# Two attention layers on Trainium2: the query and output projections as three passes of high and low parts

## The chip, the cores and the metric

One Trainium2 chip, and one of its cores. The metric is the device time of one execution in microseconds (us), taken as the median of several runs. TensorE (PE), VectorE (DVE), ScalarE (ACT), GpSimd (POOL) and SyncE (SP) each run their own instruction stream and wait for one another by semaphores.

## The reference, cut to what matters

`x` has 8 batches of 256 rows by 256 columns, and `ctx` has 8 batches of 77 rows. The program is four sublayers, each added to the residual with a tanh gate:

```
x = x + tanh(g0) * attention0(layernorm(x), ctx)
x = x + tanh(g1) * eight_experts(layernorm(x))
x = x + tanh(g2) * attention1(layernorm(x), ctx, ctx)
x = x + tanh(g3) * top2_of_7_experts_plus_shared(layernorm(x))

attention: q = X @ Wq + bq; k, v = ctx @ Wk + bk, ctx @ Wv + bv
           out = softmax(q k^T / 4) v   in 16 heads of 16, then out @ Wo + bo
```

The change concerns `X @ Wq` and `out @ Wo` in both attention layers, once for each of the 8 batches.

## The kernel before, in words

The host lays the inputs out and there is one launch. The order of every engine is written out by hand, and nothing is scheduled. The rows of `x` (`xs`, in the profile `residual`) stay on chip. The stages are attention 0 (0 to 154 us of the profile), the eight experts (to 253 us), attention 1 (to about 405 us) and the routed experts (to the end).

An attention layer is a pipeline over batches: `attention_step(layer, b, n)` exists once for each engine, and the steps 3 to 6 are a loop. The batch counter over both layers is g = b + 8*layer. Step b works on three batches at once: the scores of batch g, the weighted values of g-1, and the output projection and second norm of g-2, and it prepares the queries of g+1 and the first norm of g+2. On the engines one step is:

- PE, in order: `scores` of quarter 0 (L557), transposes of probabilities (L568), the transposes of the finished heads `out_transposes(g-2)` (L518, o_q), in layer 1 the router (L546), `weighted_values(g-1, 0)` (L577); scores 1, transposes, `norm_t(g+1)` (L518, xn), `project_out(g-2)` (L589); scores 2, transposes, `queries(g+1)` (L597); scores 3, transposes, `weighted_values(g-1, 1)` and `norm2_t(g-2)` (L518, the second norm's tile, which the profile also calls xn). Scores of quarter u wait until DVE has read quarter u-2.
- DVE, in order: `max_sub` of quarter 0 (L1306, L1310), `normalise_out(g-1, 0)` (L1317, L1319), in layer 1 `keep_logits` (L1339); `max_sub` 1, `norm_stats` of g+2 (L1242, L1247), `add_attention(g-2)` (L1327), `norm2_stats(g-2)` (L1242, L1247); `max_sub` 2, in layer 1 `centre2` (L1285), `max_sub` 3, `norm2(g-2)` (L1269 in layer 0, L1299 in layer 1), `norm(g+2)` (L1269), `normalise_out(g-1, 1)`.
- ACT moves tiles from PSUM to SBUF: `norm_t` gives `xn_t` (L959), `out_t` gives `o_t` (L996), `queries` gives `q_t` (L975); it takes the exponentials (L982) and copies probabilities (L989). In layer 0 it also makes the high part of one piece of the experts' weights in a step (L1035), and POOL the low part (L1809), after the exponential of quarter 2.
- SP issues the small DMAs that spread a batch's values into `v_blk` (L329), 16 in a step, each half after the weighted values that last read it.

The projections before are plain F32 matmuls of 256 columns, 4 for a call, each of which the profile shows as two records: `wa` (the four attention matrices of a layer) with `xn_t` or `o_t`, all F32. The experts' matmuls go otherwise already: `mm3` (L268 to L270) makes three F32R matmuls of a high and a low part (high*high, high*low, low*high) where the parts are made by a copy that rounds (high) and a subtraction (low).

## Time and profile before

| | |
|---|---|
| median of 3 runs | 904.31 us (904.05 to 904.94) |
| the profiled execution's own time | 904.48 us |
| its span, first to last instruction | 902.4 us |
| mean granted clock of TensorE | 0.994 |
| PE / DVE / ACT / POOL busy | 867.4 / 540.2 / 429.7 / 282.4 us |
| first score of steps 3 to 7, layer 0 | 55.31, 71.48, 88.16, 103.80, 119.43 us |
| first score of steps 3 to 7, layer 1 | 299.25, 315.50, 331.94, 348.19, 364.15 us |

A busy share says how long an engine had something in its pipe, not that it set the time. Matmuls overlap, so the distance between starts is the price of one, and not its duration. What ended the idle time before an instruction stands in square brackets in the timeline.

### The profile page before, as it was taken

The page shows a single profiled execution, that of the slowest core. Times are in us where ns is not written, and L with a number is a line of the kernel's source. Part 1 is how long each engine was busy: PE and PEld are TensorE (multiplying, and loading weights), DVE is VectorE, ACT ScalarE, POOL GpSimd, SP SyncE. Part 2 cuts the span into 40 slices and gives each one's busy share as a digit, 9 for nine tenths or more (in the row PEclk, how much of TensorE's full clock was granted, in tenths as well). Part 3 has the DMA queues.
Part 4 walks back from the last instruction along what each step waited for, and adds up shares of the span by engine and source line. Part 5 has one row for each costly group of instructions (what it writes and reads, how often), then busy time and mean ns, then how long its engine had stood idle before and what let it go on. Part 6 is the DMA issues. An engine that isn't in the chain of part 4 may idle for free.

```text
span 902.4 us, 17720 instructions
## 1 busy us (share of the span) xinstructions
PE 867.4 (96%) x5854; PEld 791.9 (88%) x5854; DVE 540.2 (60%) x1139; ACT 429.7 (48%) x938; POOL 282.4 (31%) x323
## 2 busy tenths in 40 slices
PE   8999999999969999996999999999999999999997
PEld 6777778999947887875988999999999999999986
DVE  5677774555568867649235463655647363645648
ACT  3556564777736655633125361634436261625431
POOL 6233423877755342035553002010110202020130
PEclk9999999999989999999999999999999999999999
DMA  5233327676610000011313242323322331323152
GB/s 200 65 102 121 116 70 273 209 220 216 183 41 7 6 6 6 7 47 58 106 54 93 58 127 67 117 62 93 91 67 74 87 119 51 116 79 100 58 180 103
DMA packets 74838, 86.94 MB, mean 96 GB/s; under 512 B 31188, under 2 KB 46962, under 8 KB 74668
## 3 DMA queue, kind: packets, MB, share of 16 engines
q1 hardware_dynamic: 70956, 79.86, 28.9%
q0 software_dynamic: 3552, 6.55, 2.2%
q8 instruction: 22, 0.36, 0.2%
q14 instruction: 20, 0.16, 0.1%
q10 hardware_dynamic: 288, 0.01, 0.0%
HBM read 64.08 MB, written 23.63 MB: 97 GB/s over the span
## 4 chain that ended last, share of the span: by engine, by line
PE 83%; SPq 7%; DVE 5%; issue 2%; ACT 2%; DMA 1%; POOL 0%; DVEq 0%; POOLq 0%; ACTq 0%
PE score L268 13%; PE score L270 13%; PE score L269 13%; PE bank_p L268 7%; PE bank_p L270 7%; PE bank_p L269 7%; PE bank L577 6%; SPq L329 5%; PE score L557 3%; PE bank_p L568 3%; PE bank L597 3%; PE bank L589 2%; PE bank L518 2%; PE bank L866 1%; DVE residual L1714 1%
## 5 line engine op out<-in xcount | busy, mean ns | idle before, releaser
L1110 ACT ACTIVATE silu<-score 128x366 f32<-128x366 f32 (+1 forms) x144 | 72.6, 504 | 285.4 <-PE score L270 285.4
L1466 DVE TENSOR_TENSOR prod<-silu,score 128x366 f32<-128x366 f32 (+1 forms) x144 | 82.0, 569 | 114.9 <-ACT silu L1110 114.9
L268 PE MATMUL score<-xe_hi,w_hi 128*128 128x366 f32 x448 | 149.1, 333 | 0.0
L270 PE MATMUL score<-xe_hi,w_lo 128*128 128x366 f32 x448 | 148.1, 331 | 0.0
L269 PE MATMUL score<-xe_lo,w_hi 128*128 128x366 f32 x448 | 148.1, 331 | 0.0
L1942 POOL DMA_INDIRECT slots_out<-yh,home_of x42 | 40.8, 972 | 336.6 <-DVE yh L1593 336.6
L268 PE MATMUL bank_p<-w_hi,hid_hi 128*122 128x256 f32 (+1 forms) x448 | 127.7, 285 | 3.5 <-issue 2.8
L270 PE MATMUL bank_p<-w_hi,hid_lo 128*122 128x256 f32 (+1 forms) x448 | 126.2, 282 | 0.0
L269 PE MATMUL bank_p<-w_lo,hid_hi 128*122 128x256 f32 (+1 forms) x448 | 126.2, 282 | 0.0
L1781 POOL TENSOR_TENSOR w_lo<-raw,w_hi 128x512 fp32r<-128x512 f32 x66 | 88.1, 1363 | 32.5 <-ACT w_hi L933 24.3
L268 PE MATMUL score<-act_hi,w_hi 128*128 (+2 forms) x256 | 86.8, 339 | 3.5 <-DVE prod L1466 3.5
L268 PEld LDWEIGHTS bank_p<-w_hi,hid_hi 128*122 128x122 f32 (+1 forms) x448 | 83.3, 186 | 4.8 <-issue 3.1
L270 PE MATMUL score<-act_hi,w_lo 128*128 (+2 forms) x256 | 86.0, 336 | 0.0
L269 PE MATMUL score<-act_lo,w_hi 128*128 (+2 forms) x256 | 85.9, 335 | 0.0
L268 PEld LDWEIGHTS score<-xe_hi,w_hi 128*128 128x128 f32 x448 | 84.5, 189 | 0.2 <-issue 0.2
L270 PEld LDWEIGHTS score<-xe_hi,w_lo 128*128 128x128 f32 x448 | 84.6, 189 | 0.0
L269 PEld LDWEIGHTS score<-xe_lo,w_hi 128*128 128x128 f32 x448 | 84.5, 189 | 0.0
L269 PEld LDWEIGHTS bank_p<-w_lo,hid_hi 128*122 128x122 f32 (+1 forms) x448 | 83.4, 186 | 0.1
L270 PEld LDWEIGHTS bank_p<-w_hi,hid_lo 128*122 128x122 f32 (+1 forms) x448 | 83.3, 186 | 0.0
L577 PE MATMUL bank<-v_blk,prob_t 128*128 128x136 f32 x640 | 80.4, 281 | 2.8 <-DMA v_blk<-values 2.0
L577 PEld LDWEIGHTS bank<-v_blk,prob_t 128*128 128x128 f32 x640 | 76.4, 190 | 4.1 <-issue 2.4
L989 ACT ACTIVATE prob_t<-bank_p 128x384 f32<-128x384 f32 (+1 forms) x128 | 48.7, 434 | 58.6 <-PE bank_p L568 58.5
(202 smaller groups left out, 1778.7 us busy)
## 6 DMA issues: line engine op xcount, KB each, us to landing
raw<-w_second_d SPq DMA_DIRECT2D x108, 256.0 KB, 2.7
raw<-w_first_d SPq DMA_DIRECT2D x72, 256.0 KB, 3.3
slot_rows<-yh SPq DMA_DIRECT2D x8, 771.0 KB, 3.8
yh<-slot_rows SPq DMA_DIRECT2D x8, 674.6 KB
v_blk<-values SPq DMA_DIRECT2D x256, 5.0 KB, 2.0
slots_out<-yh SPq DMA_DIRECT2D x8, 512.0 KB, 4.7
wa<-attn_w_d SPq DMA_DIRECT2D x8, 256.0 KB, 4.3
yh<-slots_out SPq DMA_DIRECT2D x4, 512.0 KB, 7.7
```

Of the source, the lines that this page charges most:

```text
L268: nc.tensor.matmul(o, a_hi, b_hi, start=start, stop=False)
L269: nc.tensor.matmul(o, a_hi, b_lo, start=False, stop=False)
L270: return nc.tensor.matmul(o, a_lo, b_hi, start=False, stop=stop)
L329: sp.dma_start(v_blk[h:P:HT, dt * PT:(dt + 1) * PT, h * HD:(h + 1) * HD], v_g[:, at:at + HD].rearrange("(t k) d -> k t d", t=PT)).then_inc ...
L557: last = nc.tensor.matmul(score[u % 2][:, hg * 512:hg * 512 + KC], q_t[rows, par, dt, qt * P:(qt + 1) * P], kb[rows, par, dt, :], start=Tr ...
L568: last = nc.tensor.transpose(bank_p[grp][:, i * P:(i + 1) * P], prob[u][:, j * P:(j + 1) * P], ident[:])
L577: last = nc.tensor.matmul(bank[1][:, qt * VW:(qt + 1) * VW], prob_t[:, dt * PT + j, qt * P:(qt + 1) * P], v_blk[:, dt * PT + j, :], start= ...
L989: nc.scalar.activation(prob_t[:, at:at + n, qt * P:(qt + 1) * P], bank_p[grp][:, 0:n * P].rearrange("p (j n) -> p j n", j=n), ACT.Copy).th ...
L1110: nc.scalar.activation(silu[0:rows_n, buf, 0:width], src, ACT.Silu).then_inc(silu_done, 1)
L1466: nc.vector.tensor_tensor(prod[0:rows_n, buf, 0:width], silu[0:rows_n, buf, 0:width], up, ALU.mult).then_inc(gu_free, 1)
L1781: return nc.gpsimd.tensor_tensor(w_lo[:, at, :], raw[:, slot_f, :], w_hi[:, at, :].bitcast(F32), ALU.subtract)
L1942: nc.gpsimd.indirect_dma_start(out=ye, out_offset=bass.IndirectOffsetOnAxis(ap=home_of[:, e, j:j + 1], axis=0), in_=y_out[:, j, :], in_off ...
```

## The change

Both projections become `mm3` calls, 12 F32R matmuls of 256 columns where there were 4 in F32. The high parts of the weights are made by ACT once a layer (`matrix_high`, two of them), the low parts by DVE (`matrix_low`). `xn_t` and `o_t` become F32R, so that the ACT copy that was there gives the high part; the low part is a new DVE instruction for the queries (`xn_low`, one of 512 elements for a batch) and two for the output (`o_low`, 2 of 256), both read the bank of PSUM that ACT read. The parts lie in slots of `w_hi`, `w_lo` and `act_lo` that the attention doesn't need. PE waits for the low parts (`xnl_ready`, `ol_ready`) where it waited for the high ones, `norm_t(g+1)` too, which overwrites the bank that `o_low` reads.

```diff
-        xn_t = sb("xn_t", [P, KT, S])
+        xn_t = sb("xn_t", [P, KT, S], F32R)
-        o_t = sb("o_t", [P, KT, S])
+        o_t = sb("o_t", [P, KT, S], F32R)
+        xn_lo = act_lo[:, :, (B - 2) * S:(B - 1) * S]
+        o_lo = act_lo[:, :, (B - 1) * S:]
...
             def project_out(g, o):
-                pe.wait_ge(ot_ready, g + 1)
+                pe.wait_ge(ol_ready, g + 1)
...
-                        last = nc.tensor.matmul(o[:, qt * D:(qt + 1) * D], o_t[:, dt, qt * P:(qt + 1) * P],
-                                                wa[:, dt, O, :], start=dt == 0, stop=dt == KT - 1)
+                        q = slice(qt * P, (qt + 1) * P)
+                        last = mm3(o[:, qt * D:(qt + 1) * D], o_t[:, dt, q], o_lo[:, dt, q],
+                                   by_rows(w_hi, O_SLOT)[:, dt, :], by_rows(w_lo, O_SLOT)[:, dt, :], dt == 0, dt == KT - 1)
...
             def queries(g):
-                pe.wait_ge(xnt_ready, g + 1)
+                pe.wait_ge(xnl_ready, g + 1)
...
-                        last = nc.tensor.matmul(bank[0][:, dt * S:(dt + 1) * S], wa[:, kt, Q, dt * P:(dt + 1) * P],
-                                                xn_t[:, kt, :], start=kt == 0, stop=kt == KT - 1)
+                        d = slice(dt * P, (dt + 1) * P)
+                        last = mm3(bank[0][:, dt * S:(dt + 1) * S], by_rows(w_hi, Q_SLOT)[:, kt, d], by_rows(w_lo, Q_SLOT)[:, kt, d],
+                                   xn_t[:, kt, :], xn_lo[:, kt, :], kt == 0, kt == KT - 1)
...
                 if two:
-                    pe.wait_ge(ot_ready, g - 1)
+                    pe.wait_ge(ol_ready, g - 1)
                 if not final_step:
                     norm_t(g + 1)
...
+            def matrix_high(layer, w, slot, loaded, high):
+                act.wait_ge(loaded, 16 * (layer + 1))
+                nc.scalar.activation(by_rows(w_hi, slot), wa[:, :, w, :], ACT.Copy).then_inc(high, 1)
...
+            def matrix_low(layer, w, slot, high, done):
+                dve.wait_ge(high, layer + 1)
+                nc.vector.tensor_tensor(by_rows(w_lo, slot), wa[:, :, w, :], by_rows(w_hi, slot).bitcast(F32), ALU.subtract).then_inc(done, 1)
+
+            def xn_low(g):
+
+                dve.wait_ge(xnt_ready, g + 1)
+                nc.vector.tensor_tensor(xn_lo, bank[0][:].rearrange("p (k s) -> p k s", k=KT), xn_t[:].bitcast(F32), ALU.subtract).then_inc(xnl_ready, 1)
+
+            def o_low(layer, g):
+
+                dve.wait_ge(ot_ready, g + 1)
+                for dt in range(KT):
+                    last = nc.vector.scalar_tensor_tensor(out=o_lo[:, dt, :], in0=bank[0][:, dt * S:(dt + 1) * S], scalar=bias_cols[:, layer, 2, dt:dt + 1],
+                                                          in1=o_t[:, dt, :].bitcast(F32), op0=ALU.add, op1=ALU.subtract)
+                last.then_inc(ol_ready, 1)
...
                     keep_logits(b - 3, bank[1][:, HALVES * VW:])
+                if two:
+                    o_low(layer, g - 2)
                 max_sub(g, 1, start)
                 if start:
                     scale_rows()
+                if n == 0:
+                    matrix_low(layer, O, O_SLOT, wo_high, wo_low)
                 if ahead:
                     norm_stats(layer, b + 2, False)
+                if not final_step:
+                    xn_low(g + 1)
                 if two:
                     add_attention(layer, b - 2, g - 2, bank[1])
...
+                if final_step:
+                    o_low(layer, g - 1)
...
                 norm_stats(layer, 0, layer == 0)
+                matrix_low(layer, Q, Q_SLOT, wq_high, wq_low)
                 norm(layer, 0, layer == 0)
+                xn_low(B * layer)
...
                     normalise_out(g, 1)
+                    o_low(layer, g)
                     for t in hid0_hi + hid0_lo:
...
                 if layer == 1:
+                    o_low(layer, g)
                     centre2(B - 2, g - 1)
```

The order of DVE in the loop of layer 0 (steps 3 to 6), from the weighted values to the second norm's statistics. Here `stats` and `mv` are the first norm's of g+2, and `prob_77` is quarter 1. Before:

```order
L1317 RECIPROCAL recip<-bank 128x16
L1319 TENSOR_TENSOR o_q<-bank,recip 128x2x128
L1304 REGISTER_ALU
L1306 TENSOR_REDUCE mx<-score 128x8
L1309 REGISTER_ALU
L1310 TENSOR_TENSOR prob_77<-score,mx 128x2x77x4
```

and, after the statistics of g+2:

```order
L1247 BN_AGGR mv<-stats 128x2 x2
L1327 ISA
L1327 SCALAR_TENSOR_TENSOR residual<-bank,tanh_gate,residual 128x512
```

The same places in the changed program:

```order
L1346 RECIPROCAL recip<-bank 128x16
L1348 TENSOR_TENSOR o_q<-bank,recip 128x2x128
L1297 SCALAR_TENSOR_TENSOR act_lo<-bank,bias_cols,o_t 128x256 x2
L1333 REGISTER_ALU
L1335 TENSOR_REDUCE mx<-score 128x8
L1338 REGISTER_ALU
L1339 TENSOR_TENSOR prob_77<-score,mx 128x2x77x4
```

```order
L1259 BN_AGGR mv<-stats 128x2 x2
L1291 TENSOR_TENSOR act_lo<-bank,xn_t 128x2x256
L1356 ISA
L1356 SCALAR_TENSOR_TENSOR residual<-bank,tanh_gate,residual 128x512
```

`o_low` (L1297) stands between the heads' normalisation and `max_sub` of quarter 1, and `xn_low` (L1291) between the statistics of g+2 and `add_attention`; nothing else has moved.

## Rows read from the trace of the kernel before

**Rows 1.** The page, part 1: busy time, share of the span, instructions.
```profile
PE 867.4 (96%) x5854; PEld 791.9 (88%) x5854; DVE 540.2 (60%) x1139; ACT 429.7 (48%) x938; POOL 282.4 (31%) x323
```
**Rows 2.** Windows, two steps: stretch, length, PE, PEld, DVE, ACT, POOL busy, clock, DMA.
```profile
88.16:103.80 15.64, 15.26 (x105) 12.15 (x105) 12.26 (x29) 9.19 (x20) 6.86 (x9) 1.00 0.26 89
299.25:315.50 16.25, 16.15 (x113) 13.04 (x112) 12.31 (x33) 9.36 (x20) 6.72 (x9) 1.00 0.06 7
```
**Rows 3.** Timeline of PE in step 5 of layer 0: start us, us, what.
```profile
97.24 1.89 PE L597 MATMUL bank<-xn_t,wa 128*128 128x256 f32 x8
99.06 0.79 PE L557 MATMUL score<-kb,q_t 64*128 64x308 f32 x4
...
103.24 0.63 PE L518 MATMUL bank<-ident,xn 128*128 128x128 f32 x4 [0.38 <-DVE xn L1269]
```
**Rows 4.** Timeline of DVE in the same step.
```profile
92.44 0.26 DVE L1317 RECIPROCAL recip<-bank 128x16 f32<-128x16 f32 x1 [1.71 <-PE bank L577]
...
96.16 0.75 DVE L1327 SCALAR_TENSOR_TENSOR residual<-bank,tanh_gate,residual 128x512 f32 x1 [0.31 <-PE bank L589]
...
99.90 0.80 DVE L1306 TENSOR_REDUCE mx<-score 128x8 f32<-128x616 f32 x1 [0.30 <-PE score L557]
...
101.45 2.29 DVE L1269 TENSOR_SCALAR xn<-residual,mv,rstd 128x256 f32 x4
```
**Rows 5.** Timeline of POOL in the same step.
```profile
101.34 1.27 POOL L1809 TENSOR_TENSOR w_lo<-raw,w_hi 128x512 fp32r<-128x512 f32 x1 [2.31 <-ACT w_hi L1035]
```
**Rows 6.** Timeline of DVE in step 3 of layer 1.
```profile
304.42 0.26 DVE L1317 RECIPROCAL recip<-bank 128x16 f32<-128x16 f32 x1 [2.61 <-PE bank L577]
...
308.13 0.75 DVE L1327 SCALAR_TENSOR_TENSOR residual<-bank,tanh_gate,residual 128x512 f32 x1 [0.30 <-PE bank L589]
...
313.93 0.87 DVE L1299 SCALAR_TENSOR_TENSOR xn<-xn,rstd,row 128x256 f32<-128x256 f32 x2
...
320.68 0.26 DVE L1317 RECIPROCAL recip<-bank 128x16 f32<-128x16 f32 x1 [2.60 <-PE bank L577]
```
**Rows 7.** Timeline of PE in the same step.
```profile
314.94 0.63 PE L518 MATMUL bank<-ident,xn 128*128 128x128 f32 x4
```
**Rows 8.** Groups of DVE by line, 14 to 420 us: busy, mean ns, idle before.
```profile
L1327 DVE SCALAR_TENSOR_TENSOR residual<-bank,tanh_gate,residual 128x512 f32<-128x512 f32 (+1 forms) x14 | 10.5, 751 | 9.4 <-PE bank L589 9.4
L1285 DVE SCALAR_TENSOR_TENSOR xn<-residual,mv,row 128x256 f32<-128x256 f32 x16 | 7.0, 477 | 0.1
```
**Rows 9.** Timeline of DVE, two single instructions of 512 elements.
```profile
153.61 0.69 DVE L1455 TENSOR_TENSOR act_lo<-bank,act_hi 128x512 fp32r<-128x512 f32 x1 [1.63 <-ACT act_hi L1099]
...
253.44 0.69 DVE L1405 TENSOR_TENSOR residual<-residual,yh 128x512 f32<-128x512 f32 x1
```
**Rows 10.** Windows, 20 us in the first experts.
```profile
160.00:180.00 20.00, 20.00 (x171) 20.00 (x170) 12.10 (x27) 15.78 (x40) 17.40 (x14) 1.00 0.75 226
```
**Rows 11.** Timeline of PE, first queries of either layer.
```profile
10.37 1.97 PE L597 MATMUL bank<-xn_t,wa 128*128 128x256 f32 x8 [1.02 <-ACT xn_t L959]
...
259.14 3.78 PE L597 MATMUL bank<-xn_t,wa 128*128 128x256 f32 x8 [0.69 <-ACT xn_t L959]
```
**Rows 12.** Timeline of PE in step 0 of layer 1.
```profile
267.78 1.89 PE L597 MATMUL bank<-xn_t,wa 128*128 128x256 f32 x8
```
**Rows 13.** Timeline of DVE in step 0 of layer 1.
```profile
267.77 0.74 DVE L1242 BATCH_NORM_STATS2 stats<-residual 128x6 f32<-128x256 f32 x2
...
268.71 0.77 DVE L1306 TENSOR_REDUCE mx<-score 128x8 f32<-128x616 f32 x1
```
**Rows 14.** Timeline of PE in the tail of layer 0.
```profile
134.46 2.56 PE L577 MATMUL bank<-v_blk,prob_t 128*128 128x136 f32 x20 [1.03 <-DMA v_blk<-values]
...
145.38 1.99 PE L589 MATMUL bank<-wa,o_t 128*128 128x256 f32 x8
```
**Rows 15.** Timeline of DVE in the tail of layer 0 and of layer 1.
```profile
143.79 0.27 DVE L1433 MEMSET hid_hi_even<- 64x256 f32 x1
...
396.91 0.75 DVE L1327 SCALAR_TENSOR_TENSOR residual<-bank,tanh_gate,residual 128x512 f32<-128x512 f32 x1 [1.23 <-PE bank L589]
```

More of the change, by code:

```diff
@@ L54 @@
 HC = CAP // 2
+Q_SLOT, O_SLOT = 8, 9
 EPS = 1e-5
@@ L177, in flamingo_program, with by_rows @@
         end_ffn = place[0]
+        xn_lo = act_lo[:, :, (B - 2) * S:(B - 1) * S]
+        o_lo = act_lo[:, :, (B - 1) * S:]
+        def by_rows(w, slot):
+            return w[:, slot, :].rearrange("p (k n) -> p k n", k=KT)
         yh_rows = yh[:].rearrange("p t n -> p (t n)")
@@ L217, in flamingo_program @@
         h_step = sem("h_step")
+        wq_high, wq_low, wo_high, wo_low, xnl_ready, ol_ready = (
+            sem(n) for n in ("wq_high", "wq_low", "wo_high", "wo_low", "xnl_ready", "ol_ready"))
         logit_psum, logit_done = sem("logit_psum"), sem("logit_done")
@@ L646, in attention_step @@
                     pe.wait_ge(kt_ready, 1)
-                if layer == 0 and n == 1:
-                    pe.wait_ge(wa_in, 16)
+                if n == 1:
+                    pe.wait_ge(wo_low, layer + 1)
                 if some:
@@ L691, in attention @@
                     keys(1, 0, key_bank(1, 0)).then_inc(k_first, 1)
-                else:
-                    pe.wait_ge(wq_in, 32)
-                    pe.wait_ge(wa_in, 32)
-                    pe.wait_ge(x_new, B)
                 norm_t(B * layer)
-                if layer == 0:
-                    pe.wait_ge(wq_in, 16)
+                pe.wait_ge(wq_low, layer + 1)
                 queries(B * layer)
@@ L724, in attention @@
                     values(1, 0, banks[5])
-                pe.wait_ge(ot_ready, g)
+                pe.wait_ge(ol_ready, g)
                 norm2_t(g - 2)
@@ L1056, in attention @@
                 warm_up(ACT.Exp)
+                matrix_high(layer, Q, Q_SLOT, wq_in, wq_high)
                 if layer == 0:
@@ L1062, in attention @@
                     first_keys(1)
+                matrix_high(layer, O, O_SLOT, wa_in, wo_high)
                 if layer == 1:
```

## The prediction

> **What bounds the kernel now.** The page comes first: PE is busy for 96% of the span [rows 1], and so a cheaper matmul looks like time saved. That share is an average over stages, so I read the stretch that the change touches, two windows of one step [rows 2]. PE is busy for 15.26 of 15.64 us and for 16.15 of 16.25, DVE for 12.26 and 12.31. By these sums PE is the bound and DVE has over 3 us to spare in a step. The timelines say otherwise, and they are what the reader should look at.
>
> In layer 0 PE sat idle 0.38 us before the transposes of the second norm, until DVE's `norm2` (L1269) was done [rows 3]. DVE in turn sat idle 1.71 us before the reciprocal L1317, until PE's weighted values were done [rows 4]. These two waits close a ring that runs once in a step. DVE goes from the reciprocal at 92.44 to the end of `norm2`: the four L1269 take from 101.45 to 103.74, the last two (`norm`) come at a pitch of about 0.33, so `norm2` ends near 103.09. That is 10.65 us of DVE. PE goes from 103.24 through scores 0, transposes and weighted values to the next reciprocal at 108.08 (one period of 15.64 after 92.44), 4.84 us. With 0.15 for the handover the ring is 15.64, which is the step. DVE's spare time lies in the part of the ring that PE owns.
>
> In layer 1 the ring is as tight: reciprocal at 304.42, `norm2` (L1299) ends at 314.80, PE starts its transposes at 314.94, next reciprocal at 320.68 [rows 6, 7]. That is 10.38 + 0.14 + 5.74 = 16.26, and the steps lie 16.25 to 16.44 apart. PE shows no idle time there: both engines are at the limit together. Inside DVE's part there is little idle: 0.31 before `add_attention` (PE's projection) and 0.30 before `max_sub` 3 (PE's scores) in layer 0 [rows 4], 0.30 before `add_attention` in layer 1 [rows 6].
>
> **The change part by part.**
>
> *PE, cheaper.* A call of the queries now takes from 97.24 to 99.06, where the next scores start, 1.82 us [rows 3]; less the 0.09 that any change of group costs, 1.73. In the experts 171 F32R matmuls of about the same 256 columns start in 20 us, 0.117 each [rows 10], so 12 take 1.40. Each call gains 0.33, a step 0.66, and 32 calls (16 queries, 16 outputs) 10.6 us of PE. Neither call lies in PE's part of the ring (103.24 to 108.08): in the steps this gain is off the path, and I cost it at nothing there.
>
> *`xn_low`, one for a batch.* The same form, PSUM and SBUF in, 512 elements of F32R out, takes 0.69 [rows 9]; with its gap 0.70.
>
> *`o_low`, two instructions of 256 elements for a batch.* No row has this form. One such instruction of 512 elements with PSUM in takes 0.75 [rows 8], which bounds the pair from below; two of 256 at 0.477 with no overlap [rows 8] bound it from above, 0.95. Pairs of L1299 take 0.87 [rows 6], the nearest row, and I take that. The Trainium skill (VectorE: DVE Perf Modes, section on the TRN2 errata) gives VectorE 120 cycles and one per element at 0.96 GHz where the source is PSUM. An estimate from it is 0.66 for `xn_low` and 0.78 for `o_low`, and the sum below would be 2 us smaller by it; row 9's 0.69 stands above it, and I keep the rows.
>
> Both lie inside DVE's part of the ring, `o_low` right behind the heads' normalisation and `xn_low` right before `add_attention`. The 1.71 and 2.6 us in which DVE is idle come before `o_low`'s place and don't take it in. What the 1.57 us displaces is idle time further on. In layer 1 the 0.30 before `add_attention` goes: 1.57 - 0.30 = **1.27 a step**. In layer 0 the 0.31 goes and so does most of the 0.30 before `max_sub` 3, where the exponential of quarter 2, with the w_hi and w_lo of the experts' piece behind it, also starts earlier against DVE: 1.57 - 0.61 = **0.95 a step**. The waits that PE now has on `xnl_ready` and `ol_ready` delay it by some tenths (`norm_t(g+1)` stands behind `o_low`, and the queries behind `xn_low`). Behind them stand scores 2 and 3, which DVE needs only 2 us later: they stay hidden, and PE's 0.66 pays for them.
>
> *The sum over the steps.* Steps 3 to 6: 4 x 0.95 + 4 x 1.27 = 8.9. Step 2 of either layer has the same order: 0.95 + 1.27 = 2.2. Against it go about 0.3 for waits on `v_blk` in layer 0 that a longer step covers.
>
> *Steps 0 and 1.* There is no `o_low`, but the queries wait on `xn_low`, which stands behind the statistics. Where PE came to the queries with DVE just done, that costs 0.70 - 0.33 = 0.37: step 1 of each layer and the start of layer 0, where PE already waits for `xn_t` [rows 11], 1.1 in all. `matrix_low` of Wo comes in step 0 as well. In layer 0 DVE has idle time there. In layer 1 it has not: the queries start at 267.78 while DVE does its statistics until 268.71 [rows 12, 13]. Now `matrix_low` (0.69, as L1405 [rows 9]), the statistics 0.94 and `xn_low` 0.70 follow the subtraction's end at 267.85, so the queries start near 270.2, 2.4 later, and take 0.33 less: +2.1. The scores and q_t of step 1 follow them.
>
> *The start of layer 1.* `matrix_high` and `matrix_low` of Wq fit while POOL makes the rstd. Then `xn_low` delays the queries by 0.7; they take 3.78 us there at the lower clock [rows 11], and a fifth of that is saved: 0.
>
> *The tails.* In step 7 of layer 0 PE stood 1.03 us for the v_blk DMAs [rows 14]. SP gets ahead of a step in which PE waits on DVE, so about 0.9 of it goes. `project_out` of batch 6 gains 0.33. Then `o_low` of batch 7 makes DVE wait for `o_t`, in front of four memsets of 0.27 and `norm2` [rows 15], and `add_attention` of the last batch comes 0.76 later than it did: -0.9 - 0.33 + 0.76 = -0.5. In layer 1 DVE stands for `o_t` before `centre2`; the output projection (ready for `add_attention` at 396.91 [rows 15]) and the norm behind it move by 0.8, with 0.15 from step 7 and -0.33 from batch 6: +0.6.
>
> ACT gets four copies in all, at places where it waits; SP's and POOL's orders don't change.
>
> **Sum:** 8.9 + 2.2 - 0.3 + 1.1 + 2.1 + 0 - 0.5 + 0.6 = 14.1 us. The profiled execution took 904.48 of its own time (span 902.4), 0.17 above the median shown, so the forecast is 904.3 + 14 = **918**. The bounds of `o_low` (0.75 and 0.95) move it by -1.7 and +1.1 over 14 batches.
>
> **The rivals.**
>
> *PE was the bound after all, and the change is faster.* For it: 96% busy, and no idle of PE in layer 1. The place is the ring itself: it would have to open, with `norm2` earlier than PE needs it by more than 1.57 - 0.66 us a step. Then all 32 x 0.33 us come off: 904.3 - 10.6 = 894. Against it: the 0.38 us of idle, and DVE's end 0.14 before PE's start.
>
> *The two cancel.* DVE's extra work is half hidden (PE's later waits take idle of DVE that I don't see) and PE's gain comes back in starts and tails: 904, within 0.2% (1.8 us, about what a measurement can tell from no change).
>
> *POOL lets go.* The first L1269 of the 101.45 group starts inside POOL's w_lo (101.34, 1.27 long [rows 5]) and the four take 2.29 for what takes 1.4 by the pitch. If the shift brings DVE there first, the 0.85 is not paid in five steps of layer 0: 918 - 4 = 914. The Trainium skill (SBUF — State Buffer, section Who interferes with whom) says that VectorE in such a mode and GpSimd exclude each other for a whole instruction and the first to come holds the ports. By it everything hangs on who starts first, and since w_lo hangs on the exponential of the quarter that DVE did before, both move together. That is why I don't forecast it.
>
> *Dearer than the rows.* The new instructions or handovers cost a tenth more each, the DMA waits grow, or three passes with three weight loads don't reach 0.117: 925.
>
> **How the numbers follow.** My forecast gets 0.73, POOL's case 0.09, the dearer one 0.10, the cancelling 0.03, the faster 0.05. The range goes from 911, under POOL's case with the low `o_low`, to 924. Faster by over 0.2%: 0.05. Within: 0.03. Slower: 0.92.
>
> **What would show it.** DVE in the steps near 90% busy, with no idle before L1327's and `max_sub` 3's successors; PE idle over 1 us before the second norm's transposes in every step from 2 to 6, given to DVE's `norm2`; steps of about 16.6 us in layer 0 and 17.5 in layer 1; 12 matmuls in 1.4 us; `o_low` as a pair near 0.87, `xn_low` near 0.69. The experts' stages keep their lengths. I am wrong if PE has no such idle time and the steps are shorter than 15.6 and 16.25.

## The result, and the profile after

| | before | changed |
|---|---|---|
| median of 4 runs | 904.18 us (903.57 to 904.94) | 918.2 us (917.34 to 919.49) |
| ratio | | 1.0153, 95% interval 1.0136 to 1.017 |
| profiled execution, its span | 904.48, 902.4 us | 917.9, 915.9 us |
| mean granted clock of TensorE | 0.994 | 0.987 |

The kernel is 14.0 us slower, 1.5%; the forecast was 918. The total is right. How it is made up is partly wrong, and this section and those behind it take it apart. The lines of the helpers have moved: `add_attention` is L1356 (was L1327), the reciprocal L1346, layer 0's `norm2` L1281, layer 1's L1328, `xn_low` L1291, `o_low` L1297, PE's transposes L527, the three passes L277 to L279.

The page of the changed kernel, part 1, beside [rows 1]: PE has 2.1 us less work in a longer span, DVE 23 us more.
```profile
PE 865.3 (94%) x5982; PEld 796.0 (87%) x5982; DVE 563.2 (61%) x1191; ACT 434.1 (47%) x942; POOL 283.3 (31%) x323
```
Windows of the changed kernel (columns as in [rows 2]): the same two steps, then step 0 of layer 1.
```profile
89.74:105.81 16.07, 14.86 (x112) 12.21 (x112) 13.35 (x32) 9.44 (x20) 6.87 (x9) 1.00 0.25 87
307.42:324.62 17.20, 15.75 (x122) 13.10 (x121) 13.61 (x36) 9.59 (x20) 6.73 (x9) 1.00 0.06 6
266.72:278.05 11.33, 9.47 (x42) 6.33 (x42) 7.84 (x14) 4.71 (x10) 5.05 (x7) 0.69 0.07 7
```
PE's busy time in a step fell by 0.40 in both layers, DVE's rose by 1.1 and 1.3, and the step grew by 0.43 and 0.95. The timelines show the ring (the closed chain of work and waits through PE and DVE that runs once in a step). DVE in step 5 of layer 0, against [rows 4]:
```profile
94.02 0.26 DVE L1346 RECIPROCAL recip<-bank 128x16 f32<-128x16 f32 x1 [1.71 <-PE bank L586]
...
94.65 0.87 DVE L1297 SCALAR_TENSOR_TENSOR act_lo<-bank,bias_cols,o_t 128x256 fp32r<-128x256 f32 x2
95.43 0.79 DVE L1335 TENSOR_REDUCE mx<-score 128x8 f32<-128x616 f32 x1
...
98.02 0.66 DVE L1291 TENSOR_TENSOR act_lo<-bank,xn_t 128x512 fp32r<-128x512 f32 x1
98.59 0.74 DVE L1356 SCALAR_TENSOR_TENSOR residual<-bank,tanh_gate,residual 128x512 f32 x1
...
101.94 0.79 DVE L1335 TENSOR_REDUCE mx<-score 128x8 f32<-128x616 f32 x1
...
103.48 2.28 DVE L1281 TENSOR_SCALAR xn<-residual,mv,rstd 128x256 f32 x4
```
PE in the same step, against [rows 3]:
```profile
95.65 0.65 PE L527 MATMUL bank<-ident,xn 128*128 128x128 f32 x4 [0.25 <-DVE act_lo L1297]
...
98.37 0.77 PE L577 MATMUL bank_p<-ident,prob 128*128 128x128 f32 x5
98.89 0.36 PE L277 MATMUL bank<-xn_t,w_hi 128*128 128x256 f32 x1
...
100.49 0.79 PE L566 MATMUL score<-kb,q_t 64*128 64x308 f32 x4
...
105.25 0.63 PE L527 MATMUL bank<-ident,xn 128*128 128x128 f32 x4 [0.96 <-DVE xn L1281]
```
The two idle times of 0.31 and 0.30 inside DVE's part are gone: no bracket stands behind 98.59 and 101.94. PE now waits 0.96 for `norm2`, where it waited 0.38. The queries run from 98.89 to 100.49, 1.60 where they took 1.82. The transposes ahead of them also hand over sooner: the queries start 0.52 behind them (98.37), and before the change 0.60:
```profile
96.64 0.77 PE L568 MATMUL bank_p<-ident,prob 128*128 128x128 f32 x5
```
So a call gains 0.22 + 0.08 = 0.30, close to the 0.33 of the forecast. The long wait before the reciprocal is as long as it was, 1.71: none of the new work went there.

DVE in step 3 of layer 1, against [rows 6]:
```profile
312.59 0.26 DVE L1346 RECIPROCAL recip<-bank 128x16 f32<-128x16 f32 x1 [2.61 <-PE bank L586]
...
313.30 0.87 DVE L1297 SCALAR_TENSOR_TENSOR act_lo<-bank,bias_cols,o_t 128x256 fp32r<-128x256 f32 x2
314.08 0.79 DVE L1335 TENSOR_REDUCE mx<-score 128x8 f32<-128x616 f32 x1
...
323.04 0.87 DVE L1328 SCALAR_TENSOR_TENSOR xn<-xn,rstd,row 128x256 f32<-128x256 f32 x2
```
PE's waits from 307 to 375 us (us in total, times, longest). In the kernel before the same view of these steps is empty; its windows leave PE 0.10 us of idle in step 3 (16.15 of 16.25 [rows 2]), and the timeline has it in front of the second norm's transposes (weighted values from 312.36 for 2.48, transposes at 314.94), too short to be listed as a wait.
```profile
PE bank L527 <- DVE xn L1328: 4.2, 4, 1.1
PE bank L527 <- DVE act_lo L1297: 1.3, 4, 0.3
```

The shift of each stretch, changed less before, from the starts of the same matmuls in the two traces, beside what the prediction gave it:

| stretch | forecast | measured |
|---|---|---|
| start of layer 0 (to the first scores) | +0.4 | +0.82 |
| layer 0: steps 0 and 1 / step 2 | +0.4 / +0.95 | +0.11 / +0.90 |
| layer 0: steps 3 to 6 | +3.5 | +0.04 |
| layer 0: step 7 and tail | -0.5 | +0.95 |
| experts / start of layer 1 | 0 / 0 | +0.08 / -0.03 |
| layer 1: step 0 | +2.1 | +4.16 |
| layer 1: step 1 / step 2 | +0.4 / +1.27 | +0.29 / +0.85 |
| layer 1: steps 3 to 6 | +5.1 | +3.07 |
| layer 1: step 7 and tail | +0.6 | +0.86 |
| routing / 84 us behind it / rest | 0 | +0.20 / +1.21 / +0.05 |
| sum | 14.1 | 13.56 |

Steps 2 to 6 were forecast 6.0 too dear, all else 5.4 too cheap.

Of the signs that the prediction named, the busy share of DVE did not come: 83% (13.35 of 16.07) and 79% (13.61 of 17.20) where it said near 90%. PE's wait for `norm2` is 0.96 in step 5 of layer 0 and up to 1.1 elsewhere in steps 3 to 5 of both layers, but 0.4 or less in step 6. The steps are 16.07 and 17.20 for about 16.6 and 17.5.

### The profile page after: what moved, and what is told of

The parts are those of the page before. It is cut to its first block, busy times and chain, and to the rows that moved or that the text cites. A ratio compares the mean times of both kernels' runs of the same rounds, so it can differ in the third digit from the quotient of the medians.

```text
span 915.9 us, 18031 instructions
## 1 busy us (share of the span) xinstructions
PE 865.3 (94%) x5982; PEld 796.0 (87%) x5982; DVE 563.2 (61%) x1191; ACT 434.1 (47%) x942; POOL 283.3 (31%) x323
## 4 chain that ended last, share of the span: by engine, by line
PE 77%; DVE 11%; issue 4%; SPq 3%; ACT 2%; DMA 1%; DVEq 0%; POOL 0%; ACTq 0%; POOLq 0%
PE score L277 13%; PE score L279 13%; PE score L278 13%; PE bank_p L277 7%; PE bank_p L279 7%; PE bank_p L278 7%; PE bank L586 5%; SPq L338 3%; DVE mx L1335 2%; PE score L566 2%; PE bank L527 2%; PE bank_p L577 2%; PE bank L277 2%; PE bank L278 1%; PE bank L279 1%
## 5 line engine op out<-in xcount | busy, mean ns | idle before, releaser
L277 PE MATMUL score<-xe_hi,w_hi 128*128 128x366 f32 x448 | 149.3, 333 | 0.0
L279 PE MATMUL score<-xe_hi,w_lo 128*128 128x366 f32 x448 | 148.3, 331 | 0.0
L277 PE MATMUL bank_p<-w_hi,hid_hi 128*122 128x256 f32 (+1 forms) x448 | 128.5, 287 | 3.5 <-issue 2.8
L279 PE MATMUL bank_p<-w_hi,hid_lo 128*122 128x256 f32 (+1 forms) x448 | 126.8, 283 | 0.0
L277 PE MATMUL score<-act_hi,w_hi 128*128 (+2 forms) x256 | 86.7, 339 | 3.7 <-DVE prod L1507 3.7
L277 PEld LDWEIGHTS bank_p<-w_hi,hid_hi 128*122 128x122 f32 (+1 forms) x448 | 84.0, 187 | 4.8 <-issue 3.1
L279 PE MATMUL score<-act_hi,w_lo 128*128 (+2 forms) x256 | 86.1, 336 | 0.0
L277 PEld LDWEIGHTS score<-xe_hi,w_hi 128*128 128x128 f32 x448 | 84.6, 189 | 0.2 <-issue 0.2
L279 PEld LDWEIGHTS score<-xe_hi,w_lo 128*128 128x128 f32 x448 | 84.7, 189 | 0.0
L279 PEld LDWEIGHTS bank_p<-w_hi,hid_lo 128*122 128x122 f32 (+1 forms) x448 | 84.0, 188 | 0.0
L1515 DVE TENSOR_TENSOR hid_lo<-prod,hid_hi 128x366 fp32r<-128x366 f32 (+1 forms) x136 | 76.2, 560 | 0.5 <-ACT hid_hi L1172 0.3
```

What stands on the lines that cost most here:

```text
L277: nc.tensor.matmul(o, a_hi, b_hi, start=start, stop=False)
L279: return nc.tensor.matmul(o, a_lo, b_hi, start=False, stop=stop)
L1515: nc.vector.tensor_tensor(lo, prod[0:rows_n, buf, 0:hi.shape[-1]], hi.bitcast(F32), ALU.subtract).then_inc(hid_ready, 1)
```

## The experiments

The table has the lengths of some steps (from one start of scores 0 to the next, in the profiled run) for all kernels, us. Ratios are to runs of the kernel before on the same chip, whose medians were 904.2 for the changed kernel, 905.0 for the first four runs below, 905.4 for the next four and 905.7 for the last two.

| kernel | time | ratio, 95% interval | L0 step 5, 6 | L1 step 0, 1 | L1 step 3, 6 |
|---|---|---|---|---|---|
| before | 904.2 | | 15.64, 15.63 | 7.17, 13.17 | 16.25, 15.96 |
| changed | 918.2 | 1.0153 (1.0136 to 1.0170) | 16.07, 15.49 | 11.33, 13.46 | 17.20, 16.15 |
| no low operands | 899.4 | 0.9940 (0.9922 to 0.9958) | 14.90, 14.92 | 7.22, 13.32 | 15.93, 15.61 |
| DVE's work only | 921.2 | 1.0186 (1.0163 to 1.0209) | 16.10, 16.10 | 10.13, 14.14 | 17.20, 16.51 |
| queries only | 908.8 | 1.0035 (1.0022 to 1.0048) | 15.40, 15.33 | 9.22, 13.84 | 16.43, 15.92 |
| outputs only | 911.1 | 1.0074 (1.0051 to 1.0097) | 15.78, 15.79 | 8.25, 13.21 | 16.66, 16.19 |
| o_low early | 911.3 | 1.0064 (1.0042 to 1.0087) | 15.40, 15.02 | 9.84, 13.82 | 16.43, 15.61 |
| split of Wo late | 917.9 | 1.0147 (1.0128 to 1.0167) | 16.08, 15.49 | 8.61, 14.59 | 17.19, 16.15 |
| before, stats early | 904.1 | 0.9994 (0.9980 to 1.0007) | 15.63, 15.63 | 8.27, 13.17 | 16.25, 15.96 |
| all moved | 908.1 | 1.0034 (1.0019 to 1.0050) | 15.01, 15.02 | 9.24, 14.60 | 15.93, 15.60 |
| three passes in the steps only | 902.5 | 0.9962 (0.9947 to 0.9976) | 15.03, 15.04 | 8.45, 13.16 | 15.95, 15.62 |
| no low operands, stats early | 900.1 | 0.9937 (0.9918 to 0.9957) | 15.00, 14.90 | 7.89, 13.25 | 15.93, 15.60 |

### The matmuls alone, and DVE's work alone

Without the low operands (the calls of `xn_low` and `o_low` go too, and PE waits on `xnt_ready` and `ot_ready`). The high operand stands in the low one's place, so the product of the high parts is added twice and the kernel's result is not the reference's. It is a measure of time only; from the routing on, its stages keep the lengths of before within 0.1 us:
```diff
-                                   xn_t[:, kt, :], xn_lo[:, kt, :], kt == 0, kt == KT - 1)
+                                   xn_t[:, kt, :], xn_t[:, kt, :], kt == 0, kt == KT - 1)
```


> The third pass multiplies the high part again where the low part of the operand stood, so xn_low and o_low of VectorE (and PE's waits on them) are gone, and the low part of the operands is left out of the result; the three passes, and the split of the weights, stay. Theory (the ring through DVE sets the steps, and PE's cheaper calls lie off it): 903, steps 3 to 6 at 15.6 to 16.7 us in layer 0 and 16.0 to 16.4 in layer 1 as before the change, with a few tenths each won in starts and tails. Rival (PE is the bound, DVE's work hid the gain): 894 or below, with steps shorter by 0.5 us or more.

DVE's work only, with the matmuls of before (the same edit for the output projection):
```diff
-                        last = mm3(bank[0][:, dt * S:(dt + 1) * S], by_rows(w_hi, Q_SLOT)[:, kt, d], by_rows(w_lo, Q_SLOT)[:, kt, d],
-                                   xn_t[:, kt, :], xn_lo[:, kt, :], kt == 0, kt == KT - 1)
+                        last = nc.tensor.matmul(bank[0][:, dt * S:(dt + 1) * S], wa[:, kt, Q, dt * P:(dt + 1) * P],
+                                                xn_t[:, kt, :], start=kt == 0, stop=kt == KT - 1)
```


> All of the change but the matmuls: ACT's copies and DVE's subtractions are made and waited for, and the queries and output projections are again single F32 matmuls (so the low parts of the operands are zeros that nobody reads). Theory (the ring through DVE): the steps keep the lengths of the changed kernel (16.1 to 16.4 in layer 0, 17.2 in layer 1), and only starts, tails and layer 1's step 0 grow by some tenths each: 920. Rival (PE's 0.33 us a call is on the path and pays for part of DVE's work): 32 calls x 0.3 = 10 us more than the changed kernel, 928.

The second came as the ring says: steps 3 to 5 are those of the changed kernel within 0.1, so in them PE's cheaper calls are worth nothing: in layer 0's step 5 PE waits 0.37 for `norm2` here and 0.96 in the changed kernel, and the 0.6 that two calls save becomes waiting. They count in step 6, which has no `norm_stats` (15.49 against 16.10, 16.15 against 16.51), and at the edges. The first did not. It is 5.6 us faster than before, where I expected 1.3: steps 3 to 6 got shorter by 0.5 to 0.7 in layer 0 and by 0.3 to 0.4 in layer 1. Windows of it, a step 5 and a step 3:
```profile
85.99:100.89 14.90, 14.53 (x112) 12.14 (x112) 12.16 (x29) 9.22 (x20) 6.87 (x9) 1.00 0.28 94
296.68:312.61 15.93, 15.52 (x121) 13.12 (x120) 12.33 (x33) 9.37 (x20) 6.73 (x9) 1.00 0.06 7
```
Its waits of PE, one from 100 to 160 us and one from 283 to 362:
```profile
PE bank L586 <- DMA v_blk<-values: 1.8, 1, 1.8
...
PE bank L527 <- DVE xn L1328: 1.4, 3, 0.5
```
So before the change PE's calls were on the path of every step: the 0.74 of layer 0's step 5 is two calls at 0.36 each, the 0.32 of layer 1's step 3 one call at 0.31 (1.54 and 1.59 us to the next group for 1.82, and 0.08 ahead of it). The rival that had PE as the bound was right that the calls counted, though not about the size: not 10.6 but 5.6 us. In the tail of layer 0 the profiled run gave 2.4 back. PE came earlier to the `v_blk` DMAs and waited 1.81 for them (1.03 before [rows 14]), and then ran the weighted values at half clock, 4.22 us for 2.56:
```profile
131.30 4.22 PE L586 MATMUL bank<-v_blk,prob_t 128*128 128x136 f32 x20 [1.81 <-DMA v_blk<-values]
```
The two don't add up to the change: by the ratios, DVE's work costs 16.8 and the matmuls save 5.4, which makes 11.4, and the change costs 13.8. That some of PE's gain is lost because DVE is in front is seen in steps 3 to 5; the 2.4 us are no sharp size for it, since each of the three ratios is known to about 2 us.

### One half of the change at a time

Queries only: `o_low` and the split of Wo go, the projection is a single matmul again. Outputs only: the reverse.
```diff
-                if two:
-                    o_low(layer, g - 2)
```


> Only the queries in three passes: xn_low stays, o_low and the split of Wo are gone. Theory (ring): xn_low takes in the 0.30 us of idle before add_attention, so layer 1's steps 2 to 5 grow by 0.2 to 0.35 us each and layer 0's by less than 0.2; layer 1's step 0 by some 2 us (the queries still wait for xn_low, but no split of Wo stands before it); both tails 0. Sum about +4.5: 908.5. Rival (both parts cost in proportion to their DVE time, 0.66 of 1.42 us in a step): +6.5, 911.

```diff
-                if not final_step:
-                    xn_low(g + 1)
```


> Only the output projections in three passes: o_low and the split of Wo stay, xn_low is gone. Theory (ring): layer 1's steps 2 to 5 grow by 0.45 each (0.76 less 0.30 of displaced idle), layer 0's by less than 0.2, the tails by 0.9 each, the stretch of low clock behind layer 1 by up to 1.2, layer 1's step 0 by nearly nothing since its queries wait for no DVE work: about +5.5, 909.7. Rival (in proportion to DVE time, 0.76 of 1.42): +7.5, 911.7, step 0 included.

By the ratios 3.2 and 6.7 us, together 3.9 less than the 13.8 of both. Part of it is that the idle 0.30 of layer 1 can be filled only once in a step. Layer 1's steps grew by 0.18 and 0.41, which sizes the terms: a ring of 16.25 less 0.30 of idle is 15.95; with `xn_low` it is 16.43 (+0.48), with `o_low` 16.66 (+0.71), with both 17.20 (+1.25). Another part is layer 1's step 0, +4.16 in the changed kernel and +2.05 and +1.08 here, where the clock has a share (see below). In layer 0 the queries alone make the step shorter (15.40 for 15.64), the outputs alone longer (15.78). The profiled run of the queries alone had two more stretches of half clock in layer 0 (one of them in step 2, which took 19.4), and lies 4 us above the median of its runs; the steps quoted ran at full clock.

### What set the step before: a second ring

The kernel before with one call moved:
```diff
                 max_sub(g, 0, start)
+                if ahead and two:
+                    norm_stats(layer, b + 2, False)
...
-                if ahead:
+                if ahead and not two:
                     norm_stats(layer, b + 2, False)
```


> The kernel before, with norm_stats of batch b + 2 moved from behind max_sub 1 to behind max_sub 0, into DVE's idle time, from step 2 on. Theory (ring, and PE close behind it): DVE's part of the ring falls by 1.0 us, and then PE is the bound with 15.3 us of work in a step of layer 0 and 16.15 in one of layer 1: steps near 15.3 and 16.1 to 16.2, 902 to 903. Rival (PE's own work set the step all along, DVE's waits follow it): no change, 904.5.

Nothing moved, within 0.2%. DVE of this kernel in step 3 of layer 1:
```profile
305.82 0.26 DVE L1317 RECIPROCAL recip<-bank 128x16 f32<-128x16 f32 x1 [1.64 <-PE bank L577]
...
309.53 0.75 DVE L1327 SCALAR_TENSOR_TENSOR residual<-bank,tanh_gate,residual 128x512 f32 x1 [1.25 <-PE bank L589]
...
315.32 0.87 DVE L1299 SCALAR_TENSOR_TENSOR xn<-xn,rstd,row 128x256 f32<-128x256 f32 x2
```
The reciprocal comes 0.97 sooner behind DVE's previous work than before (idle 1.64 for 2.61), and `add_attention` comes 3.71 behind the reciprocal, as before (304.42 to 308.13 [rows 6]): its wait for PE's projection grew from 0.30 to 1.25. So the ring that I read, from the reciprocal to `norm2`, had slack, and it had exactly the idle 0.30 of it. The ring that was closed starts at `add_attention`: 309.53 to the end of `norm2` at 316.19 is 6.66 of DVE, 0.15 of handover, and PE from its transposes of the second norm through scores 0 and 1 to the end of the projection takes the other 9.44 of 16.25. The projection lies in it, `norm_stats`, `xn_low` and `o_low` don't. In layer 0 the queries lie in it too, through scores 3 and the 0.30 of idle before `max_sub` 3. The run without low operands bears this out: layer 0's step lost two calls, layer 1's one. In layer 1 PE's own work is only 0.10 short of this ring before the change, and the two can be told apart only with the cheaper calls: there PE's busy time fell by 0.63 (16.15 to 15.52) and the step by 0.32, as the ring has it.

The run without low operands, with the same move of `norm_stats`:

> The run without low operands (their low part is left out of the result), and in addition norm_stats moved behind max_sub 0, which takes 1.0 us out of DVE's way between the reciprocal and norm2. Without that move its steps were 14.9 in layer 0 and 15.9 in layer 1. Theory now (those floors are PE's own work: DVE has at least 0.3 to 0.6 us of slack there): steps unchanged within 0.1, 899.4. Rival (DVE's part of the ring, 15.03 and 15.95 by the rows of before less their idle time, is the floor): steps shorten by up to 0.4 a step, 896.5.

900.1 against 899.4, and the same steps: the floors of 14.9 and 15.93 are not DVE's first ring. They are not PE's work either, as I had put it, since PE is busy for 15.52 of 15.93 and still waits 0.4 for `norm2`. They are the second ring with a cheaper projection.

### The places of DVE's work

`o_low` moved into idle time:
```diff
                 max_sub(g, 0, start)
+                if two:
+                    o_low(layer, g - 2)
                 if some:
                     normalise_out(g - 1, 0)
```


> The changed kernel with one call moved: o_low of batch g - 2 stands behind max_sub 0, before the reciprocal, where DVE is idle for 1.7 us (layer 0) and 2.6 us (layer 1) and o_t is ready 1.4 us before the reciprocal. Theory (only DVE work between the reciprocal and norm2 counts): steps 2 to 5 shorten to those of the run with the queries alone, 15.4 to 15.7 in layer 0 and 16.43 in layer 1, 0.67 and 0.77 less than in the changed kernel: 918.2 - 4 x 0.67 - 4 x 0.77 = 912.4. Rival (DVE's added work or PE's wait for o_low costs wherever it stands): 918, unchanged.

As expected, step by step: 15.40 and 16.43, the very lengths of the kernel without `o_low`. The same 0.87 us of DVE cost 0.67 and 0.77 a step in one place and nothing in the other.

The split of Wo (`matrix_low`) moved behind `norm` at the end of step 0:
```diff
-                if n == 0:
-                    matrix_low(layer, O, O_SLOT, wo_high, wo_low)
                 if ahead:
                     norm_stats(layer, b + 2, False)
...
                 if ahead:
                     norm(layer, b + 2, False)
+                if n == 0:
+                    matrix_low(layer, O, O_SLOT, wo_high, wo_low)
```


> The changed kernel with one call moved: matrix_low of Wo stands at the end of step 0 instead of before its statistics. Theory (in layer 1's step 0 it stands on the way to the queries, PE's pause gets longer by it, and with the pause the stretch at half clock): step 0 of layer 1 falls from 11.33 to the 9.2 of the run without the split of Wo, more than the 0.69 that the instruction takes: 916. Rival (only its own duration counts): 10.6 for the step, 917.5.

Step 0 of layer 1 fell by 2.7, but most of that is the clock. `xn_low` starts 4.87 us behind the first scores for 6.07: 0.60 of the 1.20 is the split, and 0.60 comes from the first scores, which ran at full clock here and at half clock in the changed kernel (DVE's `max_sub` 0 starts 0.84 behind them for 1.44). The queries and the scores behind them ran at full clock too, which is the other 1.5. So the move is worth 0.6 in this step, as the rival had it. And it did not take away PE's pause: 1.48 us before the queries. Step 1 grew by 1.1 in either layer: DVE runs late into step 1, and PE there (layer 1) waited 1.5 us for `xn_low` where it had waited 0.7. In the profile 1.6 us are left of it in layer 1, in the medians 0.3, which is no difference. Neither theory had the growth of step 1.

All moved: `o_low` and `norm_stats` early and the split late by the edits above, and in the tails:
```diff
-                    o_low(layer, g)
                     for t in hid0_hi + hid0_lo:
                         last = nc.vector.memset(t[64:P, 0, :].bitcast(F32), 0.0)
                     last.then_inc(tail_zero, 1)
+                    o_low(layer, g)
...
-                    o_low(layer, g)
                     centre2(B - 2, g - 1)
+                    o_low(layer, g)
```


> The changed kernel with o_low and norm_stats behind max_sub 0 (both in DVE's idle time), matrix_low of Wo at the end of step 0, and in the tails o_low behind the memsets (layer 0) and behind centre2 (layer 1). Theory: DVE's part of the ring falls below PE's work, which the cheaper calls have cut to 14.6 (layer 0) and 15.5 (layer 1): steps of 14.8 to 15.0 and of 15.5 to 15.7, step 0 of layer 1 near 9.2; 918.2 - 4 x 1.3 - 4 x 1.6 - 2.1 - 1 = 903.5, or less by 1 to 2 where steps 6 gain too. Rival (PE's calls of three passes bring nothing even with DVE out of the way, or the waits move elsewhere): at least 908.

DVE of it in step 3 of layer 1, and PE where the step ends:
```profile
306.22 0.84 DVE L1297 SCALAR_TENSOR_TENSOR act_lo<-bank,bias_cols,o_t 128x256 fp32r<-128x256 f32 x2
307.94 0.26 DVE L1346 RECIPROCAL recip<-bank 128x16 f32<-128x16 f32 x1 [0.89 <-PE bank L586]
...
311.33 0.75 DVE L1356 SCALAR_TENSOR_TENSOR residual<-bank,tanh_gate,residual 128x512 f32 x1 [0.21 <-PE bank L279]
...
317.13 0.87 DVE L1328 SCALAR_TENSOR_TENSOR xn<-xn,rstd,row 128x256 f32<-128x256 f32 x2
```
```profile
318.14 0.63 PE L527 MATMUL bank<-ident,xn 128*128 128x128 f32 x4 [0.39 <-DVE xn L1328]
```
The steps reached their floors, 15.01 and 15.93 (those without low operands, 14.9 to 15.0 and 15.93), with all of DVE's new work in them. From `add_attention` to `norm2` it is 6.67 as before, and PE's part is 9.12 for 9.44. The total missed by 4.6 us, at the edges: steps 1 (14.60 for 13.17 in layer 1, 13.91 for 13.01 in layer 0), step 0 of layer 1, and both tails, 1.2 and 1.6 longer than before the change.

### Three passes in the steps only

Queries of batches 3 to 7 and projections of batches 0 to 4 in three passes, all others as before; `o_low` and `norm_stats` behind `max_sub` 0, the splits in idle stretches of DVE (in step 1, and at layer 1's start for Wq). The rounded operands have places of their own, in parts of act_hi that are free then.
```diff
+                split = n is None or 2 <= n <= B - 2
...
-                    project_out(g - 2, bank[1])
+                    project_out(g - 2, bank[1], layer if split else None)
...
-                    queries(g + 1)
+                    queries(g + 1, layer if split else None)
```


> Three passes only where DVE can give the low parts without standing in the way: the queries of batches 3 to 7 and the output projections of batches 0 to 4 of each layer (steps 2 to 6). Starts, steps 0 and 1, step 7 and both tails keep the single F32 matmuls of the kernel before; o_low and norm_stats stand behind max_sub 0, the splits of Wq and Wo in idle stretches of DVE. The steps should be those of the run with all four moved, 15.0 in layer 0 and 15.9 in layer 1, and the edges those of the kernel before. Theory (the new waits cost only at the edges, and in the steps PE's own work is now the bound): layer 0 wins 2.2 in steps 2 to 6 and gives 1.0 back in step 7, where PE waits longer for the v_blk DMAs, layer 1 wins 1.6: 904.5 - 2.8 = 901.7, 0.3% faster than before. Rival (the handovers cost in the steps too, or the edges grow by the splits): 904 to 906, no gain.

902.5 (901.7 was expected) against 905.7: 0.38% faster than before, 0.24 to 0.53. The steps stand at the floors, step 1 of layer 1 at 13.16. This is the one version that keeps every low part it needs and beats both kernels, and it shows where the change lost: not in the three passes, but in where DVE made their low parts and in their use at the edges.

## Why the prediction was right, and where it was not

**What bounded the kernel before.** I said the ring from the reciprocal to `norm2`, and PE together with it in layer 1. It was the other one, from `add_attention` to the projection, and mine, less its idle time, was 0.3 us (layer 1) or 0.6 us (layer 0) shorter. The arithmetic survived, because I took these idle times off the 1.57 us: that is the slack of my ring against the real one. With DVE's additions my ring becomes the longer, and the steps are its length. Had the change been the matmuls alone, the forecast by my ring, no gain in the steps, would have been wrong by about 4 us, as the expectation of that run was. The rows had a sign of it: idle time inside DVE's part, each time for PE, meant that another path through PE ended last there.

**The gain on PE, "off the path, nothing".** Right for steps 3 to 5 of the changed kernel (the run with DVE's work only has the same steps), wrong for step 6 and for the kernel before. Its size was nearly right: 0.30 a call for 0.33, of which 0.22 lies between the call and the next scores and 0.08 ahead of the call.

**The terms of the steps, 0.95 and 1.27.** Measured 0.43 in step 5 of layer 0 and 0.95 in layer 1. Each instruction took what was forecast (0.87 for the pair, 0.66 for 0.69), but costs less than it takes: the reciprocal to `max_sub` 1 went from 0.73 to 1.41 and 1.49, so `o_low` costs 0.68 and 0.76, and `xn_low`, whose successor starts 0.57 behind it, 0.5 to 0.6. I had added a gap where neighbours overlap by about 0.1. The estimates from the Trainium skill (VectorE: DVE Perf Modes, section on the TRN2 errata) were 0.66 and 0.78: `xn_low` took 0.66, as by the page, and the pair 0.87, more than by it. In step 5 of layer 0 the account is +0.68 and +0.49, less 0.31 before `add_attention` and 0.38 before `max_sub` 3 (the 0.30 of idle, and 0.08 by which the two now overlap): +0.48, and 0.43 were measured. The four steps there came to +0.04, -0.29, +0.43 and -0.14, for 0.95 each less 0.3: step 4 no longer has its wait of 0.46 for `v_blk`, step 3 was 0.5 longer than my ring before the change already, and step 6 has no `norm_stats`, so that the first ring has 1.0 us of room there and PE's saving counts. The forecast counts it as a step like the others, in both layers (+0.19 measured in layer 1).

**Layer 1's step 0, +2.1.** Measured +4.16. PE in the changed kernel:
```profile
270.12 0.83 PE L566 MATMUL score<-kb,q_t 64*128 64x308 f32 x4
...
273.51 0.48 PE L277 MATMUL bank<-xn_t,w_hi 128*128 128x256 f32 x1 [1.86 <-DVE act_lo L1291]
273.78 0.42 PE L278 MATMUL bank<-act_lo,w_hi 128*128 128x256 f32 x1
...
276.26 1.16 PE L566 MATMUL score<-kb,q_t 64*128 64x308 f32 x4
```
The chain through the split of Wo, the statistics and `xn_low` is there, and PE waits 1.86 us for it as forecast. But the queries then run at half clock, 0.215 apart, 2.75 us for the 1.6 that they take at full clock, and so did the first scores of the step, before the wait. I had priced both at full clock. The kernel with `o_low` early has the same instructions in this step and took 9.84 for it, with the first scores at half clock too and the queries at full clock:
```profile
274.04 0.39 PE L277 MATMUL bank<-xn_t,w_hi 128*128 128x256 f32 x1 [1.48 <-DVE act_lo L1291]
...
275.66 0.79 PE L566 MATMUL score<-kb,q_t 64*128 64x308 f32 x4
```
In both the queries start 6.8 behind the first scores; the 1.5 between 11.33 and 9.84 is the clock behind that. Another 0.6 is the first scores at half clock (`max_sub` 0 comes 1.44 behind them for 0.83 before). What is left of the 4.16 is 2.05, so the chain was priced rightly, and the missing term was the clock.

**The tails, -0.5 and +0.6.** Measured +0.95 and +0.86. In the tail of layer 0 I gave 0.9 for the vanished DMA wait; it only went from 1.03 to 0.66, since SP's stream moved later too (the DMA's landing by 1.7, the step's start by 1.9). The wait for `o_low` was as named, in both:
```profile
136.15 2.56 PE L586 MATMUL bank<-v_blk,prob_t 128*128 128x136 f32 x20 [0.66 <-DMA v_blk<-values]
...
148.00 0.39 PE L277 MATMUL bank<-w_hi,o_t 128*128 128x256 f32 x1 [0.80 <-DVE act_lo L1297]
...
406.98 0.39 PE L277 MATMUL bank<-w_hi,o_t 128*128 128x256 f32 x1 [1.89 <-DVE act_lo L1297]
```

**POOL's case** did not come: the four L1281 of step 5 take 2.28 us where they took 2.29 [rows 4], since w_lo moved with them (103.37 against DVE's 103.48, and 101.34 against 101.45 before). The Trainium skill (SBUF — State Buffer, section Who interferes with whom) makes it a matter of who starts first, and the trace doesn't speak against it.

**The total** was right by luck: two errors cancelled, 6.0 too dear in the steps against 5.4 too cheap elsewhere, and of the 5.4 some 2.1 (step 0) and 1.2 (behind the routing) are the clock, for which the forecast has no term. All four runs of the changed kernel had a mean clock of 0.985 to 0.987. The sign was not luck: the run with DVE's work only shows that it rested on the right thing, the low parts on DVE, in front of `norm2`.

## What to carry to other kernels

Idle time inside a ring's part points to a second path, here a second ring, and its length was the slack of the first: write down both, and say which operations lie in each, before costing an edit. Work added to DVE cost its start-to-start pitch (0.68 to 0.76 for `o_low`) where its ring was closed and nothing where DVE waited anyway, so place it behind the last instruction before the longest wait. Price the edges (first steps, tails) apart from the steady steps: here all that lay outside steps 2 to 6 made 8.7 of the 13.6 us. And before reading a difference of 1 or 2 us as the work of an edit, look at the granted clock of that stretch in both runs.

## What the runs showed of the hardware

**The clock comes back later or sooner for the same program.** Windows at the start of layer 1, the clock is the last column but two. The kernel before:
```profile
257.00:263.00 6.00, 4.87 (x12) 3.23 (x12) 4.58 (x13) 0.64 (x2) 4.49 (x6) 0.51 0.03 3
263.00:270.00 7.00, 5.51 (x33) 3.65 (x33) 5.18 (x10) 3.65 (x8) 3.43 (x5) 1.00 0.09 8
```
The kernel before with stats early, whose instructions up to step 2 are the same:
```profile
257.90:264.00 6.10, 4.63 (x12) 2.97 (x11) 4.08 (x12) 1.34 (x3) 5.19 (x7) 0.50 0.04 3
264.00:270.00 6.00, 5.85 (x25) 3.76 (x26) 4.30 (x9) 2.50 (x6) 2.04 (x3) 0.65 0.09 8
```
The changed kernel:
```profile
266.00:270.10 4.10, 3.38 (x12) 1.90 (x12) 3.20 (x5) 1.39 (x4) 4.10 (x5) 0.50 0.08 8
270.10:273.50 3.40, 1.54 (x10) 0.87 (x9) 3.33 (x9) 2.36 (x5) 1.24 (x3) 0.98 0.08 8
273.50:276.90 3.40, 3.39 (x14) 3.04 (x16) 1.46 (x2) 0.53 (x2) 0.43 (x1) 0.52 0.08 8
```
TensorE is at 1.2 GHz (0.50) after its pause between the experts and layer 1, and comes back to 2.4 GHz at about 263 in the first and at about 268 in the second (0.65 over 264 to 270), at the cost of 1.1 us in step 0 (8.27 for 7.17). Of 19 runs of the kernel before on one chip, the 11 with a mean clock of 0.993 or 0.994 had a median of 904.3, the 8 with 0.988 to 0.990 one of 906.0. In the changed kernel the clock was back at 270.1, PE then worked for 1.54 of 3.40 us, with the pause of 1.86 in it, and the clock fell once more, just as the queries began. Falls like this one came around the end of a pause of PE, but not with every pause, and its length does not tell with which. Without low operands the clock fell behind the 1.81 us of wait for `v_blk` (0.52 in the window below), and so it did behind 1.54 in that kernel with stats early and behind 2.11 with `o_low` early. In the kernel with all moved it stayed up behind 1.92: the same 20 matmuls took 2.55 us for 4.22.
```profile
131.30:134.80 3.50, 3.50 (x16) 3.50 (x17) 0.00 (x0) 0.81 (x3) 0.00 (x0) 0.52 0.07 7
```
```profile
133.79 2.55 PE L586 MATMUL bank<-v_blk,prob_t 128*128 128x136 f32 x20 [1.92 <-DMA v_blk<-values]
```
It also stayed up behind the 1.48 us in step 0 of layer 1 with `o_low` early. So the traces show no rule by which an edit brings or spares such a fall. The stretch of low clock behind the routing was twice as long in the changed kernel as before, and the 84 us there took 1.21 more; with the split moved it was as long as in the changed kernel, with all moved as short as before, and the instructions there are the same in all three.

**Neighbours on DVE overlap.** The next instruction starts 0.08 to 0.10 us before the end of the one ahead of it that it doesn't depend on: 98.02 + 0.66 against 98.59, 94.65 + 0.87 against 95.43.
